# Narrow heads: where VectorE splits a query tile's maxima into parts

**Profile.** How to read it: one execution, slowest core, us unless ns; L and a number is a source line. 1 busy time by engine, 2 the same in 40 slices (tenths; PEclk the granted TensorE clock), 3 DMA queues, 4 the chain that set the end, 5 groups by cost and what they waited for, 6 DMA issues and landing times. The chain is left out here.

```text
span 3692.7 us, 65205 instructions
## 1 busy us (share of the span) xinstructions
PE 3289.6 (89%) x22154; PEld 2185.1 (59%) x22154; DVE 2632.9 (71%) x8703; ACT 1936.1 (52%) x5275; POOL 991.0 (27%) x960
## 2 busy tenths in 40 slices
PE   6999999987997899996899999988799649999975
PEld 4666767664554344444666676765455437888853
DVE  5888888885444878872788888887444567777756
ACT  4667767664222366674676777666222125555531
POOL 3212112233444000012221212133454332222213
PEclk9999999997998789998999999999999779999986
DMA  4140400013755312302060500011756300000010
GB/s 129 56 165 10 163 1 1 20 48 115 174 90 117 72 43 58 72 3 92 1 220 1 172 1 1 1 47 52 213 91 114 104 1 15 1 16 4 1 34 23
DMA packets 202239, 234.78 MB, mean 64 GB/s; under 512 B 20662, under 2 KB 188536, under 8 KB 201080
## 3 DMA queue, kind: packets, MB, share of 16 engines
q1 hardware_dynamic: 170968, 190.48, 16.9%
q0 software_dynamic: 30944, 40.14, 6.4%
HBM read 98.13 MB, written 133.73 MB: 63 GB/s over the span
## 5 line engine op out<-in xcount | busy, mean ns | idle before, releaser
L1783 ACT ACTIVATE p_prob<-bank,p_small 128x256 f32<-128x256 f32 (+3 forms) x1280 | 646.2, 514 | 156.9 <-DVE p_small L1955 152.1
L1955 DVE CUSTOM_DVE_ANT_0 bank<-bank,p_mask 128x256 f32<-128x256 f32 (+3 forms) x1280 | 578.6, 490 | 96.6 <-PE bank L1526 85.6
L2303 POOL TENSOR_TENSOR p_tm<-p_rope_a,p_rope_b 128x512 f32<-128x512 f32 x192 | 245.9, 1281 | 1264.2 <-DVE p_rope_b L1935 1259.8
L1526 PE MATMUL bank<-p_k,p_q 64*128 64x256 f32 (+3 forms) x3840 | 529.7, 348 | 13.9 <-ACT p_prob L1783 13.0
L1788 ACT ACTIVATE p_prT<-bank 128x512 f32<-128x512 f32 x752 | 426.6, 601 | 213.2 <-PE bank L1535 211.2
L1535 PE MATMUL bank<-g_ident,p_prob 128*128 128x128 f32 x3008 | 441.5, 285 | 55.1 <-DVE p_prob L1964 21.6
L1964 DVE TENSOR_SCALAR p_prob<-p_prob,p_small 128x256 f32<-128x256 f32 (+3 forms) x1280 | 426.5, 397 | 11.3
L1544 PE MATMUL bank<-p_prT,p_v 128*64 128x512 f32 (+1 forms) x1504 | 426.5, 615 | 0.3 <-ACT p_prT L1788 0.3
L1535 PEld LDWEIGHTS bank<-g_ident,p_prob 128*128 128x128 f32 x3008 | 331.9, 142 | 152.3 <-issue 50.1
L1526 PEld LDWEIGHTS bank<-p_k,p_q 64*128 64x128 f32 (+1 forms) x3840 | 339.2, 189 | 117.0 <-issue 65.1
L2001 DVE TENSOR_REDUCE p_nmax<-bank 128x1 f32<-128x512 f32 x512 | 320.6, 683 | 67.6 <-PE bank L1585 65.6
(11 more groups left out here) (288 smaller groups left out, 6190.5 us busy)
## 6 DMA issues: line engine op xcount, KB each, us to landing
sorted<-p_blank SPq DMA_DIRECT2D x32, 2304.0 KB, 19.1
p_w<-in_L_ffn_w SPq DMA_DIRECT2D x96, 256.0 KB, 4.7
p_h_in<-sorted SPq DMA_DIRECT2D x158, 144.0 KB, 2.8
p_k_st<-k_saved SPq DMA_DIRECT2D x16, 288.0 KB
p_q_st<-q_saved SPq DMA_DIRECT2D x16, 288.0 KB
g_stage<-in_L_ffn_wq SPq DMA_DIRECT2D x8, 512.0 KB, 4.3
g_stage<-in_L_ffn_wo SPq DMA_DIRECT2D x16, 256.0 KB, 4.8
q_saved<-p_qp SPq DMA_DIRECT2D x16, 256.0 KB, 3.4
```

The lines of the kernel that those rows point to most:

```text
L1526: ins = pe.matmul(h.use.ap[:, 0:n], q[rows, at, :], k[rows, kp, o.g, keys], start=i == 0, stop=i == 2)
L1783: act.activation(s.prob.ap[:, 0:s.o.w], s.use.ap[:, 0:s.o.w], ACT.Exp, bias=sm[:, 0, j:j + 1], scale=-1.0, accum_out=sm[:, 1, j:j + 1]).th ...
L1955: dve.tensor_tensor_reduce(x, x, A.mask[:, A.mask.shape[1] - o.w:], -1.0, FAR, ALU.add, ALU.min, o.sm.ap[:, 0, h.j:h.j + 1]).then_inc(made)
```

**Old kernel.**

| | us |
|---|---|
| median of three runs | 3705.44 |
| profiled execution, its own time | 3694.43 |
| its span | 3692.7 |
| TensorE busy over the span | 3289.6 (89%) |
| VectorE busy | 2632.9 (71%) |
| ScalarE busy | 1936.1 (52%) |
| first and last maximum reduction start at | 1215.7 and 1653.2 |
| operations of the parts on VectorE | 181 to 188 ns, 16 of each of two forms |
| the four transposes of a tile | 272 ns median of one, overlapping |

**Computes.**

```python
q = hidden_states @ Wq + bq          # 32 heads of 8
k = hidden_states @ Wk + bk          # 8 groups of 8, each repeated for 4 heads
v = hidden_states @ Wv + bv
...
scale = 1.0 / jnp.sqrt(jnp.float32(HEAD_DIM))
scores = jnp.einsum('bhqd,bhkd->bhqk', q, k) * scale
attn = jax.nn.softmax(scores, axis=-1)
out = jnp.einsum('bhqk,bhkd->bhqd', attn, v)
```

**Change tried.** The step "store_maxima" is cut in two. A new step "maxima_parts" holds VectorE's three operations and is appended directly behind the last maximum of the tile; "store_maxima" keeps the transposes, ScalarE's copy and the DMAs, and stays behind the next tile's first four maxima. The operations, their operands and their number are the same; VectorE now meets its wait for the last reduction straight behind that reduction.

```diff
-            return lambda: store_maxima(b, qt, s.use)
-
-        def store_maxima(b, qt, last):
+            parts = two_parts(b, qt, s.use)
+            return lambda: store_maxima(b, qt, parts)
+
+        def two_parts(b, qt, last):
+            s = self.step("maxima_parts", A)
+            k = qt % 2
+            s.qt, s.two_after = qt, two_read[k]
+            s.last, s.rounded, s.hi, s.lo = last, *(self.vector_made.up() for _ in range(3))
+            nmax_read[k] = s.lo
+            return s
+
+        def store_maxima(b, qt, parts):
             s = self.step("store_maxima", A)
             k = qt % 2
-            s.b, s.qt, s.last, s.use = b, qt, last, wring.take()
-            s.after, s.two_after = nm_p_read[k], two_read[k]
-            s.rounded, s.hi, s.lo = (self.vector_made.up() for _ in range(3))
-            nmax_read[k], two_read[k] = s.lo, s.use.full
+            s.b, s.qt, s.use, s.after, s.hi, s.lo = b, qt, wring.take(), nm_p_read[k], parts.hi, parts.lo
+            two_read[k] = s.use.full
             s.count = nm_stored[k]
             nm_done[b, qt] = nm_p_read[k] = s.count.up(16 * KV)
...
-        elif s.kind == "store_maxima":
+        elif s.kind == "maxima_parts":
             x, two = A.nmax[:, s.qt % 2], A.nm_two[:, s.qt % 2]
             w.wait_ge(s.last.free, s.two_after)
             dve.tensor_copy(A.nm_hi[:, :, :, :], x).then_inc(made)
```

**Estimate beforehand.** The prediction took TensorE to set the pace in the narrow-head stage: 8 us of waits removed less 2 us of later reductions gives 6 us, 3705.4 - 6 = 3699.4 us. Range: 8 times in 10 between 3691 and 3706 us.

**After the run.** New time over old: 0.9955, so close to no change.

The kernel after takes 3691.72 us (median of 10 runs, 3687.93 to 3696.58) against 3708.53 us (10 runs of before on the same chip, 3700.07 to 3721.41): ratio 0.9955, 95% interval 0.9942 to 0.9967, 12 to 22 us. Timed again on another chip: 3694.3 against 3704.3 us, ratio 0.9968 (0.9949 to 0.9986), 5 to 19 us. The change makes the kernel 10 to 17 us faster by these two central values.

A forecast was written before the change was run, and what follows sets the result against it.

The forecast's parts named there:

- TensorE sets the pace there, and the wait at the turns is on its path: Narrow-head stage: TensorE busy 383.5 of 415 us, VectorE 338.6; TensorE waits at the transposes for the fourth reduction, then the parts.
- 8 of the 11 us go, about 0.2 us a tile stay: TensorE's 11.0 us idle before the transposes of the maxima: 16 x 0.2 = 3 us should stay, leaving 8 us gained.
- the 0.22 us issue gap: TensorE's 0.22 us put down to "issue" right behind the transposes; the basis for about 0.2 us a tile staying.
- The later reductions cost TensorE 2 us at the banks: Reductions start about half a microsecond later, so TensorE may meet unfree score banks: 0.1 us a tile, 2 us in all.
- Net gain 6 us, 3699.4 us: Whole kernel: 8 us of waits removed less 2 us of cost on TensorE, 3705.4 - 6 = 3699.4 us.
- the strongest way to the other side: At the same four maxima's banks, delayed reductions stall TensorE 0.55 us a tile: 9 us more, 3714 us; slower by over 0.2%: 0.09.

**Why the prediction was right on the direction and short on the size.**

The main cause: TensorE, which sets the pace of the narrow-head stage, no longer waits at the turns of a query tile (the transposes of its parts) for VectorE, which before had to get through four reductions of the next tile, in some tiles two operations of the output too, and only then made the parts (the rounded maxima and the remainders). TensorE's idle time in front of the turns fell from 11.0 to 0.8 us, and in the whole stage from 37.2 to 28.6 us (means of two profiles each). With VectorE's new order kept and only TensorE's wait for the fourth of these reductions put back, 6.5 us stood in front of the turns again and the stage was 6.2 us longer than after the change; the timed kernel took 3702.5 us, against 3703.3 us for the kernel before on that chip. Where the clock is full before and after, about two thirds of the idle time taken away was gained, which makes the waits worth about 7 us of the stage's 13.5 (an estimate). A second effect adds to it: about 5 us less of busy time for the same instructions, at a higher granted clock.

- "TensorE sets the pace there, and the wait at the turns is on its path": right, shown by the run with the wait for the fourth reduction put back.
- "8 of the 11 us go, about 0.2 us a tile stay": mis-sized. I took the 0.22 us issue gap behind the turns for a gap that would still be charged in front of them. 0.8 us stayed in all, nearly all of it at the last tile, so 10.2 us went.
- "The later reductions cost TensorE 2 us at the banks": about right in size. With VectorE's parts left out of 14 of the 16 tiles TensorE's idle time was 2.9 us lower and the stage 1.9 us shorter; the full-clock stretches leave about 3 us for it (10.2 less 7). VectorE's idle time before reductions did take up the rest: 60.2 us without those parts, 52.2 us with them.
- "Net gain 6 us, 3699.4 us": too small. The stage is 13.5 us shorter and the two timed comparisons say 10 to 17 us. The measured 3691.72 us lies 0.7 us inside the range's lower end of 3691, and the larger chance, 0.53, had gone to a change within 0.2%; faster by more, which came, had 0.38. For the waits alone 6 us was close to what full-clock stretches give, about 7; the missing term, 5 to 6 us, is the clock. The sum priced every instruction at its old duration. In both profiles of before the granted clock is 0.80 and 0.92 over two pieces of the stage, which is about 14 and 3 us at half clock (1.2 of 2.4 GHz); in both profiles of after it is 1.00 over the same work. The first piece of work took 34.8 and then 29.8 us, with 367 matrix instructions and 0.84 us of TensorE idle time in both.
- "The delayed reductions stall TensorE by 0.55 us at every tile and nothing is saved" (the strongest way to the other side): it happened in part and in some tiles. In the fourth tile the parts were ready 3.0 us ahead of the turns, but a weight load of the maxima waited 0.31 us for its bank, and from one tile's turns to the next it took 24.52 us before and 24.37 after: 0.15 us won of a wait of 0.41. Over three tiles at full clock 1.6 us were won of 2.3. The sum behind this way's 3714 us was wrong too: 9 us of new stalls against the 8 us of waits taken away make about 3706, not 3714.

The clock part is shown as a difference, not as a mechanism. The kernel with the parts in their old place and the turns eight maxima later had before's busy time (448.7 us) although nearly all its waits at the turns were gone, so removing those waits is not enough for the shorter busy time. The three kernels with the parts in the new place or left out were busy for 442.8 to 444.1 us, the three with the parts in the old place for 445.8 to 450.2; but the moments at which the clock falls differ among all of them. With the turns one maximum later and their waits kept (10.3 us), the first piece of work ran at full clock, as after, and other pieces did not. With the parts left out of 14 tiles no turns waited at all, and the clock fell at about 1494 and 1512 us. So the 5 us came with this reordering and repeated, but what tips the clock stays open, and that it fell out as a gain here may be luck. The Trainium skill ("TensorE: Matmul & The Clock Gate", section "A second HAM failure mode: psum-queue depth-cycling") tells of another kernel in which frequent short idle moments between groups of matrix multiplications made the clock swing between its two levels. For the idle moments at the turns the traces here don't settle it: one of 1.42 us ended at 1522.20 before the change, and the clock fell at about 1524; another of 1.42 us ended at 1409.21, and the clock stayed full for over 100 us behind it; and ahead of the fall at 1340 TensorE had been busy for 18.97 of 20.1 us.

**What to carry to other kernels.**

When the pacing engine waits for small work of a second engine, look at what stands ahead of that small work in the second engine's queue. Putting it in front of the next batch's work instead of behind removed 10 us of waits, and it cost only about 3 us, because the second engine had idle time behind it; where the wait is no longer than the small work itself, as in the fourth tile, little is won. Compare the same work (same instruction counts) between profiles, split a gain into idle and busy time of the pacing engine, and check the split over a stretch in which both profiles show the same clock. Spans of two single profiles were 3692.7 and 3692.6 us here, while the timed medians were 16.8 us apart.

**What the runs showed of the hardware.**

- Behind the first 110 us of the stage the half-clock stretches sit at the same work in both profiles of one kernel: 34.78 and 34.82 us for one piece before, 29.75 and 29.77 us after. Ahead of it they came and went, 107.3 and 114.0 us for the same work before. In kernels with small reorderings they were moved or gone.
- One of the 16 copies of 128 x 32 values on VectorE took 725 ns after, against a median of 184 ns; it took 730 ns in the second profile of after, 727 ns in the kernel with the wait put back, and at most 186 ns in both profiles of before. It is a single copy of each execution, and what slows it wasn't looked into.
- A kernel against itself gave a ratio of 1.0012 with an interval of 1.0001 to 1.0022.
